# The opening of a two-layer decoder: weights issued by SyncE, first scales by Sqrt and reciprocal, constant rows moved

## The chip, the cores and the metric

The kernel runs on one core of one Trainium2 chip. The metric is the device time of one execution in microseconds; the median of several executions is compared. A profile is one more execution, recorded by the hardware profiler.

## What is computed

Two decoder blocks on x of 16 x 128 x 128 (batch, sequence, model), each with an attention, a second attention-like part on a context, and a feed-forward part, each behind a layer norm without gain and added to x. The change touches only what comes first:

```
def _layernorm(x, axis=-1, eps=1e-05):
    m = jnp.mean(x, axis=axis, keepdims=True)
    v = jnp.var(x, axis=axis, keepdims=True)
    return (x - m) / jnp.sqrt(v + eps)
...
# L0 attention: 16 heads of 8, causal
qkv = jnp.einsum('btd,de->bte', x, w_qkv)...
logits = logits + (1.0 - mask)[None, None, :, :] * big_neg
attn = jax.nn.softmax(logits, axis=-1)
...
x = x + _L0_attn_ref(_layernorm(x, axis=-1), L0_attn_w_qkv, L0_attn_w_out, L0_attn_b_out)
x = x + _L0_xattn_ref(_layernorm(x, axis=-1), ctx_768, ...)
x = x + _L0_ffn_ref(_layernorm(x, axis=-1), ...)
# the second layer follows: attention over the batch, cosine scores, a quantised feed-forward part
```

## The kernel before

The program is a row of blocks, one after another, with a barrier between them. The first is `layer0_attentions`: the two attentions of the first layer for 16 batch elements each, as one pipeline over t = 0 to 31 (self attention for t below 16, cross attention from 16). Each engine has its own instruction list, written out by hand, and every hand-over is a semaphore. The step number runs from FIRST = -4: at step t the engines normalise and transpose element t + 4, make queries and keys of t + 3, maxima of t + 2, scores and exponentials of t, and the output of t - 1. Within an engine the order is that of the list; an engine that waits holds up all that stands behind it.

The opening is what comes before and during steps -4 to -1. SyncE (`block.sync`) loads x in four quarters (L300 to L302), four batch elements each. ScalarE (`block.scalar`) issues the loads of `ident` and `signs` (L611, L612) and, by `AttentionWeights.load` (L146 to L153), of seven weights and masks; then it waits for `consts` (ident and signs), copies ident to `identb` in bf16 (L616) and makes the first `roots`: Ln (L602) and Exp with scale -0.5 (L604) of the variances of elements 0 to 3. VectorE takes the statistics of the quarter (`input_statistics`, L654 to L665), waits for the root, refines it by one Newton step of three small operations (`scales`, L672 to L676) into `rstd` and normalises element 0 (L691). TensorE waits for all weights, then transposes the normalised element (L427); ScalarE copies the result (`front_part`, L548), and so on. VectorE narrows the weights at step -4 (L163), GpSimd adds the output bias to x (L358) and multiplies the keys by head patterns (L363).

Two row blocks, `row[0]` and `row[1]` (128 x 2048 each, stored in the tiles that the profile calls over_xhi and over_xlo), hold the mask's large negative constant on a diagonal pattern; ScalarE writes them once from ident (`prepare_row`, L607), at the ends of steps -3 and -2, and SyncE later writes the maxima into one partition of each (L298). The semaphore `prepared` counts ScalarE's five constant pieces: identb, upper, side and the two row blocks. TensorE waits for three of them at step -2 (L518), SyncE for five ahead of its steps (L303). Quarters two to four of x get their statistics at steps -3, 1 and 5, their roots at steps -2, 2 and 6, and their scales at steps -1, 3 and 7. In the second half the same functions are used with k = 1.

Of the kernel before, what the change touches and what calls it, by code (L numbers as in the profile page):

```python
# [18 lines left out]
ACT = mybir.ActivationFunctionType  # L19
# [24 lines left out]
def wait(eng, sem, t, per=1, plus=0):  # L44


    value = per * t + plus
    if isinstance(value, int) and value <= 0:
        return
    eng.wait_ge(sem, value)  # L50
# [20 lines left out]
def valid(t, count):  # L71

    return not isinstance(t, int) or 0 <= t < count
# [143 lines left out]
def layer0_attentions(nc, M, d):  # L217
# [11 lines left out]
    with ExitStack() as ctx:  # L229
# [7 lines left out]
        weights = lambda t: M.cross_weights if t >= B else M.self_weights  # L237
# [12 lines left out]
        mv, rstd = sb("mv", [S, N, 2]), sb("rstd", [S, N])  # L250
# [24 lines left out]
        with nc.Block() as block:  # L275


            @block.sync
            def _(sp):
                def load_context(t):  # L280
                    wait(sp, s["front_ps"], fronts(t - 5))
                    sp.dma_start(cb[:, 0:C], d["ctx"][t - B, :, :]).then_inc(s["cload"], 16)

                def spread_rows(t):


                    p = t % 2
                    wait(sp, s["st_ps"], t, per=NG, plus=-NG)
                    if cross(t):
                        u = t - B  # L290
                        wait(sp, s["mt"], u, plus=1)
                        sp.dma_start(row[p][0:3, :].bitcast(F32), mt[0:MT, :].bitcast(F32)).then_inc(s["row"], 16)
                        wait(sp, s["l_ps"], u, per=NG, plus=-NG)
                        wait(sp, s["lt_lo"], u, plus=1)
                        sp.dma_start(floor[p][0:3, :].bitcast(F32), lt_parts[0:MT, :].bitcast(F32)).then_inc(s["lrow"], 16)
                    else:
                        wait(sp, s["back"], backs(t - 1))
                        sp.dma_start(row[p][S - 1:S, :].bitcast(F32), back[(t - 1) % 2][0:H, 0, :]).then_inc(s["row"], 16)  # L298

                for q in range(4):  # L300
                    sp.dma_start(x[:, 4 * q:4 * q + 4, :],
                                 d["x"][4 * q:4 * q + 4].rearrange("b p d -> p b d")).then_inc(s[f"x{q}"], 16)  # L302
                sp.wait_ge(s["prepared"], 5)  # L303
                for t in range(FIRST, N):
                    if valid(t + 4, N) and cross(t + 4):
                        load_context(t + 4)
                    if valid(t + 1, N):
                        spread_rows(t + 1)
                    if t == B - 2:
                        sp.wait_ge(s["floors"], 2)  # L310
                    if t == 3:
                        M.cross_weights.load(sp, d, s["cross_weights"])
                    if t >= 8:
                        load_experts(sp, M, d, s["next"], t - 8)
                    if t >= 25:
                        load_later(sp, M, d, s["later"], t - 25)
                    if 2 <= t < 18:
                        sp.wait_ge(s["blank"], 4)
                        sp.dma_start(M.slots[0:E * REGION, :].rearrange("(q n p) c -> q p n c", n=8, p=S)[t - 2],
                                     M.blank[:, :].rearrange("p (a c) -> p a c", a=1).broadcast_to([S, 8, ROW])).then_inc(s["filled"], 16)  # L320
                    if t == 18:
                        sp.dma_start(M.slots[E * REGION:, :].rearrange("(n p) c -> p n c", n=2),
                                     M.blank[:, :].rearrange("p (a c) -> p a c", a=1).broadcast_to([S, 2, ROW])).then_inc(s["filled"], 16)
                sp.wait_ge(s["next"], 16 * (5 + 2 * E))
                sp.wait_ge(s["filled"], 16 * 17)
                sp.wait_ge(s["later"], 16 * 12)
# [88 lines left out]
            def _(pe):  # L415
# [98 lines left out]
                for t in range(FIRST, N + 1):  # L514
                    if t == -3:
                        pe.wait_ge(s["masks"], 4)
                    if t == -2:
                        pe.wait_ge(s["prepared"], 3)  # L518
                    if t == 0:
                        pe.wait_ge(s["heads"], 5)  # L520
                    if t == B - 4:
                        pe.wait_ge(s["cross_prepared"], 5)
                        pe.wait_ge(s["floors"], 2)
                    if valid(t, N):
                        scores(t)
                        if cross(t):
                            floors(t, (0, 1))
                    if t >= -1:
                        back_part(t)
                    front_part(t)  # L530
                    if valid(t, N) and cross(t):
                        floors(t, (2, 3))
                    if valid(t + 2, N):
                        maxima(t + 2)
                    if -3 <= t < N:
                        values(t)

            @block.scalar
            def _(act):
# [57 lines left out]
                def roots(k, g):  # L597


                    r = slice(B * k + 4 * g, B * k + 4 * g + 4)  # L600
                    wait(act, s[f"var{k}"], g, plus=1)
                    nc.scalar.activation(log[:, r], var[:, r], ACT.Ln).then_inc(s[f"ln{k}"], 1)  # L602
                    wait(act, s[f"ln{k}"], g, plus=1)
                    nc.scalar.activation(root[:, r], log[:, r], ACT.Exp, scale=-0.5).then_inc(s[f"root{k}"], 1)  # L604

                def prepare_row(p):
# [3 lines left out]

                act.dma_start(ident[:, :], d["ident"]).then_inc(s["consts"], 16)  # L611
                act.dma_start(M.signs[:, :], d["signs"]).then_inc(s["consts"], 16)  # L612
                M.self_weights.load(act, d, s["weights"])
                act.wait_ge(s["consts"], 32)
                W = M.self_weights
                nc.scalar.activation(W.identb[:, :], ident[:, :], ACT.Copy).then_inc(s["prepared"], 1)  # L616
                roots(0, 0)
                for t in range(FIRST, N + 1):
                    if t == -2:
                        act.wait_ge(s["heads"], 4)  # L620
                    if valid(t, N):
                        exps(t, range(NG))
                    if t >= -1:
                        back_part(t)
                    if valid(t + 1, N) and cross(t + 1):
                        high_parts(t + 1)
                    if t <= N - 4:
                        front_part(t)
                    if t == -4:
                        act.wait_ge(s["weights"], 16 * W.loads)  # L630
                        nc.scalar.activation(W.upper[:, :].rearrange("p (j k) -> p j k", j=4),
                                             W.upperf[:, :].rearrange("p (a k) -> p a k", a=1).broadcast_to([S, 4, S]),
                                             ACT.Copy, scale=-BIG).then_inc(s["prepared"], 1)
                        nc.scalar.activation(W.side[:, :], W.sidef[:, :], ACT.Copy).then_inc(s["prepared"], 1)
                    if t == -3:
                        act.wait_ge(s["heads"], 4)
                    if valid(t + 3, N):
                        split_queries(t + 3)
                    if t in (-2, 2, 6):
                        roots(0, (t + 6) // 4)  # L640
                    if t in (5, 9, 13, 17):
                        roots(1, (t - 5) // 4)
                    if t in (-3, -2):
                        prepare_row(t + 3)

            @block.vector
            def _(dve):
# [19 lines left out]
                def scales(k, g):  # L667


                    r = slice(B * k + 4 * g, B * k + 4 * g + 4)  # L670
                    wait(dve, s[f"root{k}"], g, plus=1)
                    nc.vector.scalar_tensor_tensor(square[k][:, :], root[:, r], -0.5, root[:, r], ALU.mult, ALU.mult).then_inc(s[f"square{k}"], 1)  # L672
                    wait(dve, s[f"square{k}"], g, plus=1)
                    nc.vector.tensor_tensor(slope[k][:, :], square[k][:, :], var[:, r], ALU.mult).then_inc(s[f"slope{k}"], 1)
                    wait(dve, s[f"slope{k}"], g, plus=1)
                    nc.vector.scalar_tensor_tensor(rstd[:, r], slope[k][:, :], 1.5, root[:, r], ALU.add, ALU.mult).then_inc(s[f"ready{k}"], 1)  # L676

                def statistics(t):
# [56 lines left out]
                nc.vector.memset(cb[:, C:], 1.0).then_inc(s["masks"], 1)  # L735
                dve.wait_ge(s["masks"], 2)
                input_statistics(0)
                scales(0, 0)
                for t in range(FIRST, N + 1):
                    b, c = valid(t - 1, N), valid(t + 2, N)  # L740
                    if b:
# [1449 lines left out]
```

## Time and profile before

| | us |
|---|---|
| median of three runs | 806.65 (806.61, 806.65, 810.84) |
| profiled execution | 807.06 |
| its span, first to last instruction | 805.3 |
| mean granted TensorE clock, share of full | 0.868 |

A time in the profile counts from the start of the span. The profiled execution's own time is longer than its span by what lies around it. Busy times are those of PE (TensorE's matmuls), PEld (its weight loads), DVE (VectorE), ACT (ScalarE) and POOL (GpSimd); SPq and ACTq are DMA issues of SyncE and ScalarE. A bracket at the end of a timeline row gives the engine's idle time before it and what ended it.

### The profile page before, as it was taken

How to read it: one execution, taken by the hardware profiler on the slowest of the kernel's cores; microseconds unless marked ns; L12 is line 12 of the kernel's file. 1: busy time of each engine (PE TensorE's matmuls, PEld its weight loads, DVE VectorE, ACT ScalarE, POOL GpSimd, SP SyncE). 2: the span in 40 equal slices, each digit the busy share in tenths (PEclk: the TensorE clock that was granted, in tenths of full speed). 3: DMA queues.
4: the chain of work that ended last, by engine and by line, in shares of the span. 5: the costliest groups of instructions: out<-in, count | busy, mean ns of one | idle time of the engine just before them, and what ended most of it. 6: DMA issues, size and time to landing. Idle time of an engine off the chain costs nothing. (4 is left out here: it accounts for less than half of the span.)

```text
span 805.3 us, 16987 instructions
## 1 busy us (share of the span) xinstructions
PE 622.4 (77%) x6347; PEld 457.9 (57%) x6377; DVE 480.8 (60%) x1294; ACT 372.2 (46%) x801; POOL 234.0 (29%) x337
## 2 busy tenths in 40 slices
PE   4795999888999974356999913889999884875865
PEld 2453555555666543234998912667878773553554
DVE  2454554568878766742444336575756554458995
ACT  5472765768676722125444441634444423323432
POOL 3131222434444211761445560031313130230000
PEclk9898899999999995566999965999999997556797
DMA  3013243442212211115566441100000000000000
GB/s 98 2 31 90 56 105 104 108 113 71 56 38 73 68 39 48 51 55 172 202 211 213 170 105 31 53 2 2 2 2 2 2 2 1 1 0 1 13 15 26
DMA packets 53135, 48.95 MB, mean 61 GB/s; under 512 B 10331, under 2 KB 45645, under 8 KB 52797
## 3 DMA queue, kind: packets, MB, share of 16 engines
q1 hardware_dynamic: 47037, 41.09, 17.0%
q0 software_dynamic: 2496, 4.27, 1.7%
q10 hardware_dynamic: 3520, 2.50, 1.2%
q8 instruction: 51, 0.84, 0.4%
q14 instruction: 31, 0.25, 0.1%
HBM read 18.68 MB, written 15.54 MB: 42 GB/s over the span
## 5 line engine op out<-in xcount | busy, mean ns | idle before, releaser
L568 ACT ACTIVATE ptx<-bank 128x512 f32<-128x512 f32 x128 | 66.1, 602 | 99.4 <-PE bank L481 99.3
L1557 POOL COPY ptx<-over_pt 32x512 f32<-32x512 f32 x64 | 39.0, 610 | 138.6 <-DVE over_pt L1527 135.8
L1117 POOL DMA_INDIRECT results<-moe_y,moe_dest x46 | 45.3, 984 | 59.3 <-DVE moe_y L1254 51.4
L722 DVE SCALAR_TENSOR_TENSOR ptx<-ptx,bank 128x512 f32<-128x512 f32 x64 | 41.1, 684 | 25.2 <-PE bank L490 23.5
L707 DVE TENSOR_REDUCE l_m<-bank 128x4 f32<-128x512 f32 x64 | 40.9, 679 | 20.7 <-PE bank L465 20.7
L381 POOL TENSOR_TENSOR x<-x,l_back 128x128 f32<-128x128 f32 x32 | 14.6, 456 | 132.9 <-ACT l_back L581 121.8
L477 PE MATMUL bank<-ke 32*128 32x512 f32 x256 | 36.8, 641 | 19.4 <-issue 15.7
L1457 ACT ACTIVATE ke<-bank 64x512 f32<-64x512 f32 x64 | 38.0, 594 | 16.2 <-PE bank L1388 15.3
L681 DVE BATCH_NORM_STATS2 l_stats<-x 128x6 f32<-128x128 f32 x32 | 9.3, 291 | 54.6 <-POOL x L381 54.6
L707 DVE TENSOR_REDUCE l_m_raw<-bank 128x4 f32<-128x512 f32 x64 | 40.7, 674 | 0.1
L1112 POOL DMA_INDIRECT slots<-xs,moe_pos x32 | 32.3, 1010 | 28.6 <-DVE moe_pos L1197 18.6
L1431 PE MATMUL bank<-over_ot,over_wo 128*128 128x128 f32 x256 | 33.4, 285 | 6.1 <-DVE over_ot L1533 6.1
L1500 DVE COPY over_q<-bank 128x512 f32<-128x512 f32 x32 | 22.1, 691 | 24.7 <-PE bank L1388 24.7
L363 POOL TENSOR_TENSOR ke<-ke,heads 128x512 f32<-128x512 f32 x32 | 33.3, 1041 | 10.5 <-ACT ke L548 9.0
L508 PE MATMUL bank<-ptx,ke 128*32 128x128 f32 x1024 | 34.6, 276 | 2.3 <-DVE ptx L722 2.2
L1431 PEld LDWEIGHTS bank<-over_ot,over_wo 128*128 128x128 f32 x256 | 30.3, 194 | 8.1 <-DVE over_ot L1533 7.0
L508 PE MATMUL bank<-ptx,head_ones 128*32 128x128 f32 x1024 | 33.9, 273 | 0.0
L1040 ACT ACTIVATE moe_h<-bank,ptx 128x256 f32<-128x256 f32 x48 | 19.7, 471 | 28.6 <-PE bank L962 28.5
L727 DVE RECIPROCAL l_rden<-bank 128x128 f32<-128x128 f32 x32 | 30.4, 950 | 3.5 <-PE bank L508 3.5
L1421 PE MATMUL bank<-ptx,over_v 128*64 128x128 f32 x512 | 31.5, 276 | 0.0
L1421 PEld LDWEIGHTS bank<-ptx,over_v 128*64 128x64 f32 x512 | 27.6, 137 | 5.4 <-issue 4.8
L508 PEld LDWEIGHTS bank<-ptx,ke 128*32 128x32 f32 x1024 | 26.1, 109 | 7.1 <-issue 3.6
(344 smaller groups left out, 1636.0 us busy)
## 6 DMA issues: line engine op xcount, KB each, us to landing
slots<-blank SPq DMA_DIRECT2D x16, 528.0 KB, 4.7
ptx<-w SPq DMA_DIRECT2D x12, 578.0 KB
ke<-w SPq DMA_DIRECT2D x11, 578.0 KB, 3.3
w<-in_w SPq DMA_DIRECT2D x16, 256.0 KB
moe_xb<-slots SPq DMA_DIRECT2D x23, 132.0 KB
x<-in_x SPq DMA_DIRECT2D x4, 256.0 KB, 5.3
w<-results SPq DMA_DIRECT2D x4, 256.0 KB, 5.8
w<-results ACTq DMA_DIRECT2D x4, 256.0 KB, 5.6
```

The lines of the kernel that those rows point to most:

```text
L363: nc.gpsimd.tensor_tensor(kxx[t % 2][:, :, :], front[(t - 3) % 4][:, 1, :].rearrange("p (a k) -> p a k", a=1).broadcast_to([128, 4, S]), M ...
L477: nc.tensor.matmul(score_bank[g][:, :], k[r, :], qxx[t % 4][r, :, :].rearrange("p j q -> p (j q)"), start=True, stop=False, skip_group_che ...
L508: mm = nc.tensor.matmul(pv_bank[32 * g:32 * g + 32, part * S:(part + 1) * S], w, probs[t % 2][:, g, j * S:(j + 1) * S], start=(j == 0), st ...
L568: nc.scalar.activation(probs[t % 2][:, g, :], score_bank[g][:, :], ACT.Exp, scale=SCALE0).then_inc(s["probs"], 1)
L707: nc.vector.tensor_reduce(mx[:, 4 * g:4 * g + 4], top_bank[g][:, :].rearrange("p (j k) -> p j k", j=4), AX.X, ALU.max, negate=True).then_i ...
L722: nc.vector.scalar_tensor_tensor(probs[t % 2][:, g, :], probs[t % 2][:, g, :], 1.0, floor_bank[g][:, :], ALU.min, ALU.max).then_inc(s["cli ...
L1112: nc.gpsimd.indirect_dma_start(M.slots, bass.IndirectOffsetOnAxis(pos[:, k, 4 * q + j:4 * q + j + 1], 0), M.xs[:, 4 * q + j, :], None).the ...
L1117: nc.gpsimd.indirect_dma_start(M.results, bass.IndirectOffsetOnAxis(dest[j % 4][:, n:n + 1], 0), y[j % 4][:, n, :], None, bounds_check=2 * ...
L1421: mm = nc.tensor.matmul(o_bank[r // 4][j:j + 64, r % 4 * S:(r % 4 + 1) * S], v[t % 3][:, h // 8, h % 8 * HB:(h % 8 + 1) * HB], ptx[t % 2][ ...
L1431: mm = nc.tensor.matmul(y_bank[:, 0:S], wo[:, r, :], ot[t % 2][:, r, :], start=r == 0, stop=r == PAIR - 1)
L1457: nc.scalar.activation(ke[h, r, j, :], ring[at_block(t, r, 1) % 3][h, :], ACT.Copy).then_inc(s["ke"], 1)
L1557: nc.gpsimd.tensor_copy(ptx[t % 2][r, :, r], pt[t % 2][r, :, :]).then_inc(s["spread"], 1)
```

## The change

SyncE issues the seven weights between the first and the second quarter of x; ScalarE keeps only ident and signs. ScalarE's first work is row block 0, then Sqrt of the first four variances, then identb; row block 1 is written at the end of step -1. VectorE's first scales are the reciprocal of that root, with no Newton step. Since the first set of roots no longer counts on `ln0`, `square0` and `slope0`, the waits on these use plus=k. TensorE waits for four pieces of `prepared` at step -2; SyncE waits for four ahead of its steps and for the fifth at step 0.

```diff
-                for q in range(4):
+                def load_input(q):
                     sp.dma_start(x[:, 4 * q:4 * q + 4, :],
                                  d["x"][4 * q:4 * q + 4].rearrange("b p d -> p b d")).then_inc(s[f"x{q}"], 16)
-                sp.wait_ge(s["prepared"], 5)
+
+                load_input(0)
+                M.self_weights.load(sp, d, s["weights"])
+                for q in range(1, 4):
+                    load_input(q)
+                sp.wait_ge(s["prepared"], 4)
                 for t in range(FIRST, N):
+                    if t == 0:
+                        sp.wait_ge(s["prepared"], 5)
...
                     if t == -2:
-                        pe.wait_ge(s["prepared"], 3)
+                        pe.wait_ge(s["prepared"], 4)
...
-                    wait(act, s[f"ln{k}"], g, plus=1)
+                    wait(act, s[f"ln{k}"], g, plus=k)
...
-                M.self_weights.load(act, d, s["weights"])
                 act.wait_ge(s["consts"], 32)
                 W = M.self_weights
+                prepare_row(0)
+                act.wait_ge(s["var0"], 1)
+                nc.scalar.activation(root[:, 0:4], var[:, 0:4], ACT.Sqrt).then_inc(s["root0"], 1)
                 nc.scalar.activation(W.identb[:, :], ident[:, :], ACT.Copy).then_inc(s["prepared"], 1)
-                roots(0, 0)
...
-                    if t in (-3, -2):
-                        prepare_row(t + 3)
+                    if t == -1:
+                        prepare_row(1)
...
-                    wait(dve, s[f"square{k}"], g, plus=1)
+                    wait(dve, s[f"square{k}"], g, plus=k)
...
-                    wait(dve, s[f"slope{k}"], g, plus=1)
+                    wait(dve, s[f"slope{k}"], g, plus=k)
...
                 input_statistics(0)
-                scales(0, 0)
+                dve.wait_ge(s["root0"], 1)
+                nc.vector.reciprocal(rstd[:, 0:4], root[:, 0:4]).then_inc(s["ready0"], 1)
```

## Rows read from the trace of the kernel before

**Rows 1.** The page's part 4, the chain that ended last, by engine:
```profile
...
DVE 7%; PE 1%; issue 1%; ACT 0%; DVEq 0%
...
```

**Rows 2.** Timeline, first 12 us: start, length (us), engine, line, operation, [idle before <-releaser].
```profile
...
0.74 2.08 SPq L301 DMA_DIRECT2D x<-in_x  x4
...
1.78 0.52 ACTq L146 DMA_DIRECT2D self_wide_q<-in_self_wq  x1
...
4.52 0.87 DVE L654 BATCH_NORM_STATS2 l_stats<-x 128x6 f32<-128x128 f32 x4 [3.47 <-DMA x<-in_x]
5.03 0.46 ACTq L153 DMA_DIRECT2D self_bo<-in_self_bo  x1
5.18 0.23 POOL L340 TENSOR_SCALAR copies<-signs 128x2 f32<-128x2 f32 x1 [2.39 <-DMA signs<-in_signs]
...
5.52 1.28 ACT L616 ACT_TABLE_LOAD   x1 [5.52 <-issue]
...
8.66 1.28 ACT L604 ACT_TABLE_LOAD   x1
9.95 0.21 ACT L604 ACTIVATE l_root<-l_log 128x4 f32<-128x4 f32 x1
10.19 0.16 DVE L672 SCALAR_TENSOR_TENSOR l_square<-l_root 128x4 f32<-128x4 f32 x1 [4.29 <-ACT l_root L604]
...
10.78 0.35 DVE L691 TENSOR_SCALAR l_xn<-x,l_mv,l_rstd 128x128 f32<-128x128 f32 x1
...
11.28 0.45 PE L427 MATMUL bank<-ident,l_xn 128*128 128x128 f32 x1 [11.28 <-DVE l_xn L691]
...
```

**Rows 3.** Transfers issued in the first 40 us: KB, us to landing.
```profile
...
x<-in_x SPq DMA_DIRECT2D x4, 256.0 KB, 5.3
...
ident<-in_ident ACTq DMA_DIRECT2D x1, 64.0 KB, 3.3
...
self_bo<-in_self_bo ACTq DMA_DIRECT2D x1, 64.0 KB, 5.5
signs<-in_signs ACTq DMA_DIRECT2D x1, 1.0 KB, 3.9
...
```

**Rows 4.** Line 301, the four loads of x: spread of the landing.
```profile
...
DMA to landing us min/median/max: 3.7/5.3/7.5
```

**Rows 5.** Timeline, 12 to 36 us, same columns as rows 2:
```profile
...
12.03 0.87 DVE L654 BATCH_NORM_STATS2 l_stats<-x 128x6 f32<-128x128 f32 x4
...
14.12 0.29 DVE L698 COPY ke<-bank 128x128 f32<-128x128 f32 x1 [0.75 <-PE bank L498]
...
15.40 1.89 ACT L607 ACTIVATE over_xhi<-ident 128x2048 fp32r<-128x2048 f32 x1
...
19.74 2.48 DVE L707 TENSOR_REDUCE l_m<-bank 128x4 f32<-128x512 f32 x4 [4.27 <-PE bank L465]
...
31.89 2.07 ACT L568 ACTIVATE ptx<-bank 128x512 f32<-128x512 f32 x4 [6.22 <-PE bank L481]
...
```

**Rows 6.** Timeline around ScalarE's table load at line 1027:
```profile
...
309.41 0.30 ACT L1048 ACTIVATE moe_before<-moe_upperf 128x128 bf16<-128x128 f32 x1
309.73 1.28 ACT L1027 ACT_TABLE_LOAD   x1
...
311.73 0.23 ACT L1027 ACTIVATE moe_p<-moe_z 128x32 f32<-128x32 f32 x1 [0.72 <-DVE moe_z L1169]
...
```

**Rows 7.** Groups by line and form, ScalarE and VectorE: count, busy us, mean ns.
```profile
...
L1090 ACT ACTIVATE root<-rstd 128x4 f32<-128x4 f32 x4 | 0.8, 206 | 17.7 <-DVE rstd L1269 17.7
...
L1274 DVE RECIPROCAL rstd<-root 128x4 f32<-128x4 f32 x4 | 0.7, 170 | 0.3 <-ACT root L1090 0.3
...
```

**Rows 8.** Stretch 24 to 25 us (granted clock after POOL), then timeline, line 465:
```profile
24.00:25.00 1.00, 1.00 (x7) 0.21 (x8) 0.00 (x0) 0.97 (x4) 0.56 (x1) 0.50 0.00 0
...
24.79 2.09 PE L465 MATMUL bank<-ke 32*128 32x512 f32 x8
...
34.89 1.14 PE L465 MATMUL bank<-ke 32*128 32x512 f32 x8
...
```

## The prediction

> **What bounds the kernel now.** I read first the chain that ended last [rows 1]: its shares sum to about 9% of the span, all in the last block of the program. It can't be followed back to the opening, so the opening has to be read. What carries a gain of the opening to the end is the order of the work itself: one core, one stage after another, and each pair step of the first layer waits for the one before.
>
> The second view is the timeline of the first 12 us [rows 2]. The reader is to follow one chain there. The first quarter of x has landed when VectorE starts its statistics at 4.52. ScalarE issues nine transfers of its own until 5.03 + 0.46 = 5.49 and starts its first table load at 5.52. Then come the copy to identb, the load for Ln, Ln, the load for Exp (8.66) and Exp (9.95), which leaves root at 10.16. VectorE starts the square at 10.19, two more small operations follow, the first normalisation starts at 10.78 and TensorE's first transpose at 11.28. The square's row says that VectorE sat idle for 4.29 ahead of it, and for root. So the opening is bound by ScalarE: by its issues until 5.49, then by three table loads of 1.28 and three short ACTIVATEs.
>
> The third view is the list of transfers of the first 40 us [rows 3], which gives the landing: ident 0.74 + 3.3 = 4.04, signs 1.23 + 3.9 = 5.13 (GpSimd starts on signs at 5.18, [rows 2]), the last weight, the bias row, 5.03 + 5.5 = 10.53. TensorE waits for all seven weights ahead of its first transpose; they were there 0.7 us before it ran. That is the second thing in line, close behind the first.
>
> **The change, part by part.**
>
> *Weights to SyncE.* ScalarE drops seven issues, from 1.78 to 5.49 [rows 2]: 3.7 us of its time, but only what lies behind the landing of signs at 5.13 counts. After the change ScalarE waits for ident and signs, issued as before; I take 5.18, when GpSimd passed the same two. SyncE issues x's first quarter at 0.74 and the weights from 0.74 + 0.52 = 1.26 (four issues of x take 2.08). From the first weight to the last was 5.03 - 1.78 = 3.25, so the bias row goes out at 4.5, 0.5 earlier than now. Landing: with ident's 3.3 it is there at 7.8, with its own 5.5 of today at 10.0. I take 8.7, nearer to the lower end, since x's other three quarters (768 KB) now go out after the weights and not beside them.
>
> The Trainium skill, "DMA: Bandwidth & Descriptors", section "Queues, rings and completion order", says that SyncE's and ScalarE's queues are rings on the same 16 engines, served in turns, and that each ring is taken in order. By that rule the bias row is at the lower end, near 7.8, and the sum below stays 804.7; by its own row of today, 10.0, it would be 805.5. The trace fits the rule: 64 KB needed 3.3 us as ident, early, and 5.5 us as the bias row, in the crowd [rows 3].
>
> x's second quarter is issued at about 5.0, behind seven weights, not at 1.26. Its landing then lies between 5.0 + 3.7 = 8.7 and 5.0 + 7.5 = 12.5 [rows 4]; with the median 5.3 it is 10.3. Its statistics started at 12.03 before, and after them VectorE still idled 0.75 for TensorE [rows 5]. Moved 2 us ahead, they are wanted at 10.0, and a landing is harmless until 10.8. I cost it at nothing; the upper end costs 1.7. Quarters three and four are not read until steps 1 and 5.
>
> *The first table load.* The row block is now the first ACTIVATE. Does its table load wait for ident and signs, or run ahead? Before, it came right behind the last issue and doesn't tell. A later one does [rows 6]: ScalarE ended a copy at 309.71, loaded the table for Exp at 309.73, was done at 311.01, and the ACTIVATE then sat 0.72 for VectorE. The load didn't wait with its ACTIVATE. So after the change the load should run from about 1.8 to 3.1, hidden under the transfers. If it does wait, it costs 1.28.
>
> *Row block ahead of the roots.* 128x2048, 1.89 us [rows 5]: 5.18 to 7.07. This is added to the path that sets the start.
>
> *Square root for Ln and Exp.* A load of 1.28 (7.08 to 8.36) and Sqrt on 128x4, 0.21 [rows 7]: root at 8.57. Gone are the identb copy ahead of it, a load, Ln, a load and Exp. No further load is added later: the roots of the second quarter begin with a load of Ln in either version. If the table of the copy served Sqrt as well, 1.28 more would go; Sqrt has its own load in the later stages, so I give this little.
>
> *Reciprocal.* 128x4 takes 0.17 [rows 7], in place of three operations from 10.19 to 10.78. With the 0.03 of a hand-over: 8.60 to 8.80, then the normalisation, and TensorE 0.50 after its start, as before (10.78 to 11.28): 9.30. The weights (8.7) are there by then, the identb copy (0.31) now runs behind the Sqrt, hidden under the normalisation and the transpose.
>
> *Row blocks out of steps -3 and -2.* They held ScalarE from 15.40 and again for 1.9 us after the roots, and with them its copies of the front. But neither copy is what the next step waits for: TensorE's products for the maxima ran on to 19.7, and VectorE's four reductions, which waited 4.27 for them, took 2.48 more [rows 5]. Removing the two blocks there moves nothing on that path: 0. The second block now comes at step -1, in ScalarE's 6.22 us of idling ahead of the first exponentials [rows 5], which cover its 1.9. If that cover were gone it would cost up to 1.9.
>
> *Waits.* Those on ln, square and slope with k in place of 1 count one increment fewer for the first set, which no longer gives any: 0. TensorE waits for four prepared pieces instead of three, all done by step -4: 0. SyncE's wait for the fifth stands at step 0, before a row transfer that needs ScalarE's copy of that step anyway: 0.
>
> **The sum.** 11.28 - 9.30 = 2.0 us earlier start; the rest 0. The profiled execution took 807.06 (span 805.3 and 1.8 around it), 0.4 above the median of 806.65. So 805.1 for such an execution and 804.7 for the median.
>
> **The rivals.**
>
> *A second bound takes over.* Either the weights land at 10.0 and TensorE starts about 0.1 later, at 10.1 (gain 1.2), or the first table load waits for the transfers (gain 2.0 - 1.28 = 0.7). For it: the last weight was only 0.7 ahead. Against: [rows 6] for the load, less competition for the weights. 805.4 to 806.0.
>
> *Not what it says: the second quarter of x replaces the wait.* At 12.5 the statistics delay VectorE by 1.7, and 0.3 is left: 806.3. Beyond 12.8 the change loses. For it: the slowest of the four transfers took 7.5. Against: that one competed with the weights.
>
> *Better than the opening.* TensorE's clock was granted at half, 1.2 GHz, in stretches such as around 24 us [rows 8], behind VectorE's reductions, for which TensorE had waited; the same eight matmuls took 2.09 there and 1.14 ten us later. A stretch costs 0.95 by these rows alone, twice that if the rest of the step's products slow as much; I take 1.4. If the shift spares one or two of these stretches near the opening: 803.3 to 801.9.
>
> *Slower.* The same mechanism, other sign: an earlier start meets the granted clock otherwise, in the first steps. One stretch more leaves a gain of 0.6, two cost 0.8 net (807.5); it decides from the second. For it: one of the three runs of before was 810.84, 4.2 above the others, so such losses occur with no change at all. Against: the idle gaps ahead of the drops, VectorE's reductions, keep their lengths, and no part of the change touches them.
>
> The Trainium skill, "TensorE: Matmul & The Clock Gate", section "What's actually happening", says that the slow start depends on where the first matmul falls and differs from run to run. By that rule both of the last two can happen; the trace of one execution can't show which.
>
> **How the numbers follow.** Forecast 804.7: 0.52, own range 804.2 to 805.2. Second bound: 0.20. Second quarter of x: 0.06. Better: 0.12. Slower: 0.10. The range from 803.0 to 806.9 takes in the first three and about half of the clock cases, 0.89 on paper; it is kept that wide as the landing times are bounds, not knowledge. What a measurement of this kernel can tell from no change is about 0.5%, 4.0 us: below 802.6 or above 810.7. The forecast and its two milder rivals are all within. Faster takes two slow stretches spared, half of that case, 0.06; slower takes four or more stretches or a disturbed median, 0.04; the same 0.90.
>
> **What would show it.** Right: no table load of ScalarE between 3.1 and 5.2, the row block starting near 5.2, one table load between it and Sqrt, the first transpose near 9.3, the first exponentials near 29.9 in place of 31.89, and every later stage some 2 us earlier. Wrong in a step: the first load at 5.2 (the load waits); the transpose well after the normalisation (weights); statistics of the second quarter past 10.8 with a wait on x; half clock in other slices than before; ScalarE still in the second row block when the first scores are there.

## The result and the profile after

The change makes the kernel a little faster: 805.31 us in the median against 807.48, and over the pairs of runs a ratio of 0.9962 with a 95% interval of 0.9947 to 0.9977, that is 3.1 us less, between 1.9 and 4.3; the medians differ by 2.2. The profiled execution took 805.42 (span 803.6, granted clock 0.866) against 807.06. The same kernel taken a second time gave 0.9959, 0.9936 to 0.9981.

The timeline of the changed kernel, 0 to 36 us, with the columns of [rows 2]; the rows answer to those of [rows 2] and [rows 5], and the two of line 472 to those of line 465 in [rows 8]:

```profile
...
1.79 1.28 ACT L614 ACT_TABLE_LOAD   x1 [1.79 <-issue]
...
4.00 0.87 DVE L662 BATCH_NORM_STATS2 l_stats<-x 128x6 f32<-128x128 f32 x4 [2.95 <-DMA x<-in_x]
4.15 0.43 SPq L153 DMA_DIRECT2D self_bo<-in_self_bo  x1
4.62 1.53 SPq L301 DMA_DIRECT2D x<-in_x  x3
...
4.93 1.91 ACT L614 ACTIVATE over_xhi<-ident 128x2048 fp32r<-128x2048 f32 x1 [1.85 <-DMA signs<-in_signs]
...
6.86 1.28 ACT L624 ACT_TABLE_LOAD   x1
8.15 0.21 ACT L624 ACTIVATE l_root<-l_var 128x4 f32<-128x4 f32 x1
...
8.39 0.18 DVE L747 RECIPROCAL l_rstd<-l_root 128x4 f32<-128x4 f32 x1 [3.04 <-ACT l_root L624]
8.61 0.34 DVE L699 TENSOR_SCALAR l_xn<-x,l_mv,l_rstd 128x128 f32<-128x128 f32 x1
...
9.10 0.45 PE L434 MATMUL bank<-ident,l_xn 128*128 128x128 f32 x1 [9.10 <-DVE l_xn L699]
...
9.85 0.86 DVE L662 BATCH_NORM_STATS2 l_stats<-x 128x6 f32<-128x128 f32 x4
...
17.55 2.48 DVE L715 TENSOR_REDUCE l_m<-bank 128x4 f32<-128x512 f32 x4 [4.28 <-PE bank L472]
...
20.55 0.63 PE L430 MATMUL bank<-ke,self_wq 128*128 128x128 f32 x2
...
23.46 1.99 PE L472 MATMUL bank<-ke 32*128 32x512 f32 x8
23.57 1.89 ACT L614 ACTIVATE over_xlo<-ident 128x2048 fp32r<-128x2048 f32 x1
...
25.55 2.48 DVE L715 TENSOR_REDUCE l_m<-bank 128x4 f32<-128x512 f32 x4 [4.45 <-PE bank L472]
...
30.69 2.06 ACT L575 ACTIVATE ptx<-bank 128x512 f32<-128x512 f32 x4 [5.23 <-PE bank L488]
...
33.48 1.14 PE L472 MATMUL bank<-ke 32*128 32x512 f32 x8
...
```

Two more rows of the kernel before, which answer to those at 20.55 and 25.55:

```profile
...
22.64 0.39 PE L423 MATMUL bank<-ke,self_wq 128*128 128x128 f32 x2
...
26.96 2.48 DVE L707 TENSOR_REDUCE l_m<-bank 128x4 f32<-128x512 f32 x4 [3.67 <-PE bank L465]
...
```

The transfers issued in the changed kernel's first 40 us, as in [rows 3]:

```profile
...
x<-in_x SPq DMA_DIRECT2D x4, 256.0 KB, 4.6
...
self_bo<-in_self_bo SPq DMA_DIRECT2D x1, 64.0 KB, 4.0
signs<-in_signs ACTq DMA_DIRECT2D x1, 1.0 KB, 3.7
...
```

What to see. ScalarE's first table load runs at 1.79, ahead of the data; the row block starts at 4.93, when signs has landed (3.7 after its issue, it was 3.9); one load, Sqrt, reciprocal, and the first transpose stands at 9.10 where 11.28 stood. The bias row was issued at 4.15 and landed 4.0 later, at 8.15: no wait for it. x's second quarter was no wait either: VectorE went from the normalisation at 9.59 straight to the statistics at 9.85. The stretch from the first transpose to the first reductions is as long as before, 8.45 (9.10 to 17.55) against 8.46 (11.28 to 19.74). Behind it the two executions part. It is not the second maxima's products, which took 1.99 against 2.09, but the small products ahead of them: that with the query weights took 0.63 at 20.55, and 0.39 at 22.64 in the kernel before. So the second reductions start only 1.4 ahead, at 25.55 against 26.96, and the first exponentials at 30.69, only 1.2 ahead of 31.89. The second row block sits at 23.57 in ScalarE's pause, of which 5.23 are left.

The lead at later points of the same two traces: the last reciprocal of the first layer's two attentions starts at 298.63 against 299.42, 0.8 ahead, and the end is 1.7 ahead. So the lead of 2.2 was neither kept nor simply lost; it went up and down by about 1 on the way.

### The profile page after: what moved, and what is told of

Same layout as the page of the kernel before. It is cut to its first block and busy times, and to the rows that moved or that the text cites. A ratio compares the mean times of both kernels' runs of the same rounds, so it can differ in the third digit from the quotient of the medians.

```text
span 803.6 us, 16984 instructions
## 1 busy us (share of the span) xinstructions
PE 626.1 (78%) x6347; PEld 459.3 (57%) x6377; DVE 480.2 (60%) x1292; ACT 370.8 (46%) x799; POOL 233.6 (29%) x337
```

## Experiments

All ratios are to the kernel before, run on the same chip; a difference in us is the ratio's distance from 1 times the median of before there. The three series ran on three chips, so kernels of different series are compared by these ratios.

### The parts by themselves

**Weights alone.** The kernel before with SyncE's part of the diff and ScalarE's `M.self_weights.load(act, ...)` gone; roots and row blocks as before.

```diff
-                for q in range(4):
-                    sp.dma_start(x[...], ...)
+                load_input(0)
+                M.self_weights.load(sp, d, s["weights"])
+                for q in range(1, 4):
+                    load_input(q)
...
-                M.self_weights.load(act, d, s["weights"])
```

> The kernel before with one part of the change: SyncE issues the weights, the rest as before. Theory A (the time follows TensorE's first transpose, and the weights' seven issues on ScalarE held it): table load at 1.8 behind the two remaining issues, identb at 4.95, loads and roots until 8.27, three small operations, first transpose at 9.4 against 11.28 before and 9.10 in the full change; so about 1.9 us of gain, nearly all of the full change. Rival B (Sqrt, the reciprocal and the moved row blocks carry it): first transpose after 10.3, gain under 1.

Measured: 0.9970 (0.9952 to 0.9987), 2.4 us less. Its timeline has identb at 5.05, the root of Exp at 8.19 and the first transpose at 9.51:

```profile
...
5.05 0.31 ACT L620 ACTIVATE self_identb<-ident 128x128 bf16<-128x128 f32 x1 [1.98 <-DMA signs<-in_signs]
...
8.19 0.20 ACT L609 ACTIVATE l_root<-l_log 128x4 f32<-128x4 f32 x1
...
9.51 0.45 PE L432 MATMUL bank<-ident,l_xn 128*128 128x128 f32 x1 [9.51 <-DVE l_xn L695]
...
```

1.8 of the 2.2 us of the start come from this part alone. The other two parts, Sqrt with the reciprocal and the row block ahead of it, nearly cancel: together 0.4.

**Sqrt and reciprocal alone.** Weights stay on ScalarE, row blocks where they were.

```diff
-                roots(0, 0)
+                act.wait_ge(s["var0"], 1)
+                nc.scalar.activation(root[:, 0:4], var[:, 0:4], ACT.Sqrt).then_inc(s["root0"], 1)
...
-                scales(0, 0)
+                dve.wait_ge(s["root0"], 1)
+                nc.vector.reciprocal(rstd[:, 0:4], root[:, 0:4]).then_inc(s["ready0"], 1)
```

> The kernel before with Sqrt and reciprocal alone; weights on ScalarE, row blocks where they were. Theory A: root at 8.6 and scales at 8.85, but the last weight lands at 10.5, so the first transpose is held by the weights at about 10.6; gain 0.7. Rival B: first transpose at 9.4, gain 1.9, the weights are no bound.

Measured: 0.9986 (0.9970 to 1.0002), 1.1 us less, not clear of none. The timeline shows why: the element is normalised at 9.59 and TensorE still starts at 11.36, released by the bias row.

```profile
...
5.50 0.69 ACTq L153 DMA_DIRECT2D self_bo<-in_self_bo  x1
...
6.22 1.28 ACT L616 ACT_TABLE_LOAD   x1 [6.22 <-issue]
...
9.59 0.35 DVE L692 TENSOR_SCALAR l_xn<-x,l_mv,l_rstd 128x128 f32<-128x128 f32 x1
...
11.36 0.45 PE L427 MATMUL bank<-ident,l_xn 128*128 128x128 f32 x1 [11.36 <-DMA self_bo<-in_self_bo]
...
```

So the weights were the second thing in line, as the prediction had it, and this part is worth little without the other. The first of the rows says why it was 11.36 and not the 10.6 expected: ScalarE's last issue started at 5.50 here and took 0.69, and its first table load came at 6.22, not 5.52.

**Row blocks alone.** Both blocks at the end of step -1 in the kernel before; SyncE waits for `prepared` at steps -1 and 0.

```diff
-                    if t in (-3, -2):
-                        prepare_row(t + 3)
+                    if t == -1:
+                        prepare_row(0)
+                        prepare_row(1)
```

> The kernel before with both row blocks written at the end of step -1, in ScalarE's pause, and nothing else. Theory A: first transpose at 11.3 and first exponentials at 31.9 as before, gain 0. Rival B (ScalarE's copies of the front, held 1.15 and 0.5 by the blocks, carry part of the gain): first exponentials 0.5 to 1.2 earlier and as much off the time.

Measured: 0.9992 (0.9973 to 1.0011), no difference. ScalarE's copy of the front at step -2 came 4.8 us after the first transpose instead of 5.9 (17.21 - 11.28 in the kernel before), yet the reductions followed it at the same distance as ever (8.46):

```profile
...
11.70 0.45 PE L428 MATMUL bank<-ident,l_xn 128*128 128x128 f32 x1 [11.70 <-DVE l_xn L693]
...
16.52 0.49 ACT L549 ACTIVATE ke<-bank 128x384 f32<-128x384 f32 x1 [0.59 <-PE bank L428]
...
20.16 2.48 DVE L709 TENSOR_REDUCE l_m<-bank 128x4 f32<-128x512 f32 x4 [4.28 <-PE bank L466]
...
32.53 2.06 ACT L569 ACTIVATE ptx<-bank 128x512 f32<-128x512 f32 x4 [3.30 <-PE bank L482]
...
```

In this trace, then, ScalarE's freed copies moved nothing up to the reductions. The time agrees, but its interval alone would still allow a gain of 2.2 us.

**Row block 0 back, Sqrt first.** The full change with Sqrt as ScalarE's first work and row block 0 at the end of step -3; TensorE waits for three prepared pieces at step -2, as before.

```diff
-                act.wait_ge(s["consts"], 32)
...
-                prepare_row(0)
                 act.wait_ge(s["var0"], 1)
                 nc.scalar.activation(root[:, 0:4], var[:, 0:4], ACT.Sqrt).then_inc(s["root0"], 1)
+                act.wait_ge(s["consts"], 32)
...
-                    if t == -1:
-                        prepare_row(1)
+                    if t in (-3, -1):
+                        prepare_row((t + 3) // 2)
```

> The full change, but Sqrt is ScalarE's first work, and row block 0 goes back to the end of step -3. Theory A: Sqrt at 5.35 behind its table load at 1.8, scales at 5.8; now the weights bind: the bias row lands at 8.15, first transpose at 8.2 to 8.3, 0.85 ahead of the full change; 3.0 off the time of before. Rival B: the block in step -3 costs about 1 again, no gain over the full change. Rival C (the granted clock, not the start, decides the sum): the first exponentials are not ahead by the same 0.85.

Measured: 0.9954 (0.9938 to 0.9971), 3.7 us less. The root is there at 5.7 and the element normalised at 6.3, but TensorE starts at 8.80, held by the bias row, which took 4.6 here:

```profile
...
5.49 0.20 ACT L622 ACTIVATE l_root<-l_var 128x4 f32<-128x4 f32 x1 [2.41 <-DVE l_var L672]
...
5.94 0.35 DVE L698 TENSOR_SCALAR l_xn<-x,l_mv,l_rstd 128x128 f32<-128x128 f32 x1
...
8.80 0.45 PE L434 MATMUL bank<-ident,l_xn 128*128 128x128 f32 x1 [8.80 <-DMA self_bo<-in_self_bo]
...
```

The block's 1.9 us ahead of the roots was on the path, but only 0.3 us of it counted in these two traces, because the weights come right behind. In the times the step from 3.1 or 3.3 to 3.7 us is inside the intervals.

### The bound behind: weights awaited where they are used

**Weights split.** The kernel just shown, with three more semaphores for the weights: TensorE's wait ahead of the first transpose is gone, VectorE waits for the query and key weights, GpSimd for the bias row, TensorE for the rest at steps -3 and 1; x's second quarter goes out ahead of the output weight, and its statistics stand at step -2.

```diff
+                M.self_weights.load(sp, d, s["weights"], lambda: load_input(1), s["keys"], s["bias"], s["outer"])
-                for q in range(1, 4):
+                for q in range(2, 4):
...
-                            pool.wait_ge(s["weights"], 16 * M.self_weights.loads)
+                            pool.wait_ge(s["bias"], 16)
...
-                pe.wait_ge(s["weights"], 16 * M.self_weights.loads)
...
+                    if t == 1:
+                        pe.wait_ge(s["outer"], 16)
...
+                    if t == -3:
+                        pe.wait_ge(s["weights"], 16 * M.self_weights.loads)
...
-                        dve.wait_ge(s["weights"], 16 * M.self_weights.loads)
+                        dve.wait_ge(s["keys"], 32)
...
-                    if t in (-3, 1, 5):
+                    if t in (-2, 1, 5):
```

> The fourth kernel, with TensorE no longer waiting for all seven weights ahead of its first transpose: each weight is awaited where it is used, the bias row goes out ahead of the output weight and x's second quarter ahead of that, and the second quarter's statistics stand at step -2. Theory A (the time follows the first transpose): normalised element at 6.3, first transpose at 6.4, 2.7 ahead of the full change and 2.4 ahead of the fourth kernel; 5.0 to 5.5 off the time of before. Rival B (a transfer of x or a weight is awaited next): first transpose at 6.4, but the first reductions less than 1.5 ahead of the full change's 17.55. Rival C (the clock): reductions 2.5 ahead, first exponentials not.

Measured: 0.9925 (0.9898 to 0.9952), 6.0 us less than before, 3.3 under the changed kernel's median in the same series (799.42 against 802.72); six of its seven runs lie below eleven of the other's twelve.

```profile
...
6.50 0.45 PE L442 MATMUL bank<-ident,l_xn 128*128 128x128 f32 x1 [6.50 <-DVE l_xn L709]
...
14.94 2.48 DVE L725 TENSOR_REDUCE l_m<-bank 128x4 f32<-128x512 f32 x4 [3.14 <-PE bank L480]
...
27.67 2.06 ACT L586 ACTIVATE ptx<-bank 128x512 f32<-128x512 f32 x4 [5.22 <-PE bank L496]
...
```

The first transpose is 2.6 ahead of the changed kernel's in its first profile, the reductions 2.6 and the exponentials 3.0. The waits, the order of the loads and the place of the statistics changed together here, and their shares were not taken apart. Over these kernels the time follows the first transpose: starts of 11.3 to 11.7, 9.51, 9.1 to 9.4, 8.80 and 6.50 go with 0.7 to 1.1 (neither clear of nothing), 2.4, 3.1 to 3.3, 3.7 and 6.0 us. In every one the time fell by 0.6 to 1.4 us more than the first transpose moved from 11.28, also in the two where it came no earlier. Each excess is inside its interval; where it comes from is not shown.

### The clock in the first steps

**The changed kernel again**, unaltered.

> The changed kernel once more, unaltered, for the spread of its profile and a second interval. Theory A: first transpose again near 9.1, gain again 2 to 3. Theory C (which of the first steps run at half clock differs from run to run): first transpose the same within 0.2, but the first exponentials, 30.69 in the first profile, differ by up to 1.4.

Measured: 0.9959 (0.9936 to 0.9981). Its timeline:

```profile
...
9.40 0.45 PE L434 MATMUL bank<-ident,l_xn 128*128 128x128 f32 x1 [9.40 <-DVE l_xn L699]
...
22.54 2.09 PE L472 MATMUL bank<-ke 32*128 32x512 f32 x8
...
27.35 1.14 PE L484 MATMUL bank<-ke 32*128 32x512 f32 x8 [1.99 <-DVE l_m L715]
...
29.02 2.06 ACT L575 ACTIVATE ptx<-bank 128x512 f32<-128x512 f32 x4 [3.89 <-PE bank L488]
...
```

It started 0.3 later than the first profile of the same kernel and reached the exponentials 1.7 earlier. The products differ: those of the first scores (line 484) took 1.14 here and 1.69 there, the second maxima's reductions began 24.72 here and 25.55 there. The last reciprocal of the first layer starts at 295.56 here, 298.63 there. So two executions of one program lie 1.7 us apart after the first steps and 3 us apart at the end of the attentions.

**The kernel before again**, one execution.

> The kernel before once more, unaltered, one look. ScalarE's nine issues of the opening took until 5.49 in the first profile; if their length differs from run to run, the first transpose comes after 11.28 here (11.4 to 11.9), and the mean start that the change removes is later than the 11.28 of the prediction. Otherwise 11.28 within 0.1.

```profile
...
5.54 1.28 ACT L616 ACT_TABLE_LOAD   x1 [5.54 <-issue]
...
11.29 0.45 PE L427 MATMUL bank<-ident,l_xn 128*128 128x128 f32 x1 [11.29 <-DVE l_xn L691]
...
```

First transpose at 11.29, as in the first profile; the exponentials at 32.46, 0.6 later. The expectation of a later start was not met in this execution. In the two other kernels with the same issues on ScalarE the first load does stand later, at 5.95 and 6.22. Over the four traces the mean is 5.81, 0.3 after the 5.52 of the prediction's row; but both traces of the kernel before itself have it at 5.52 and 5.54. SyncE's issues of the same weights took 0.43 to 0.51 in every trace.

**Unused multiplications ahead of the first transpose.** The changed kernel with TensorE kept at work from 1.06 on.

```diff
+                pe.wait_ge(s["masks"], 1)
+                for n in range(24):
+                    nc.tensor.matmul(M.bank[5][:, 0:S], m[:, :], m[:, :], start=True, stop=True)
                 pe.wait_ge(s["consts"], 32)
```

> The changed kernel with 24 additional 128x128 multiplications of a zeroed tile on TensorE from about 1.0 on, ahead of the first transpose (their result is not used). Theory C (half clock in the first steps costs about as much as the whole change gives): the first transpose stays at 9.1, its products run at the full clock, the products for the first maxima take 1.14 in place of 2.09 and the first reductions come about 1.8 earlier, near 15.7; 1 to 2 off the time. Rival (the opening is bound by the other engines): reductions within 0.5 of 17.55, no gain. If the additional products stay at half clock, they end near 11.3 and cost 2.

Measured: 0.9957 (0.9936 to 0.9979), the same as without them.

```profile
...
1.06 6.97 PE L521 MATMUL bank<-l_m 128*128 128x128 f32 x48 [1.06 <-DVE l_cb L746]
...
9.58 0.31 PE L434 MATMUL bank<-ident,l_xn 128*128 128x128 f32 x1 [1.55 <-DVE l_xn L702]
...
15.43 2.09 PE L472 MATMUL bank<-ke 32*128 32x512 f32 x8
...
```

The first transpose took 0.31 in place of 0.45, which fits a higher clock behind the additional work. But it didn't hold: TensorE had been without work for 1.55 ahead of the first transpose, the granted clock went from 1.00 (9 to 10 us) over 0.87 to 0.50 (11 to 13 us), and the maxima's products took 2.09 as before. The expectation, reductions near 15.7, missed; they came at 17.54.

**The same, and in the gaps.** As above, and 8 more at the end of steps -2 and -1, where TensorE waits for VectorE's reductions.

```diff
                     if -3 <= t < N:
                         values(t)
+                    if t in (-2, -1):
+                        for n in range(8):
+                            nc.tensor.matmul(M.bank[5][:, 0:S], ident[:, :], ident[:, :], start=True, stop=True)
```

> As the kernel before it in this list, and 8 more unused multiplications of ident at the end of TensorE's steps -2 and -1, while it would wait for VectorE's reductions. Theory C: full clock from the first transpose on to step 0, reductions near 15.7 and 22.2, first exponentials about 4 ahead of 30.69, near 26.7; 3 to 5 off the time of the changed kernel. Rival: the same reductions as without the additional work, or later by what it holds TensorE.

Measured: 0.9903 (0.9873 to 0.9933), 7.8 us less than before, 4.7 under the changed kernel's median in the same series; all six of its runs lie below all twelve of the other's.

```profile
...
1.06 7.09 PE L521 MATMUL bank<-l_m 128*128 128x128 f32 x48 [1.06 <-DVE l_cb L749]
...
9.16 0.30 PE L434 MATMUL bank<-ident,l_xn 128*128 128x128 f32 x1 [1.01 <-DVE l_xn L705]
...
13.76 1.14 PE L472 MATMUL bank<-ke 32*128 32x512 f32 x8
...
24.86 2.06 ACT L581 ACTIVATE ptx<-bank 128x512 f32<-128x512 f32 x4 [2.68 <-PE bank L488]
...
```

The maxima's products took 1.14, the exponentials started at 24.86, 5.8 ahead of the first profile of the changed kernel and 4.2 ahead of the second. The granted clock reads full in every 3 us stretch from 3 to 36. In the first profile of the changed kernel it reads full up to 27 as well, so what tells the two apart there is the length of the products.

**In the gaps alone.** The changed kernel with the 8 at steps -2 and -1, none ahead.

> The changed kernel with the 8 unused multiplications at the end of steps -2 and -1 only, none ahead of the first transpose. Theory C: the first steps run at half as before (first reductions 17.5), and the clock stays full from about 18 on; first exponentials near 27.8 to 28.2, about 1.5 to 2 off the changed kernel's time. Rival (the work ahead of the first transpose is what keeps the clock): first exponentials as in the changed kernel, 29.0 to 30.7.

Measured: 0.9915 (0.9884 to 0.9946), 6.9 us less than before.

```profile
...
15.53 1.92 PE L472 MATMUL bank<-ke 32*128 32x512 f32 x8
...
17.70 1.95 PE L546 MATMUL bank<-ident 128*128 128x128 f32 x16
...
21.89 1.14 PE L472 MATMUL bank<-ke 32*128 32x512 f32 x8
...
27.42 2.06 ACT L578 ACTIVATE ptx<-bank 128x512 f32<-128x512 f32 x4 [2.68 <-PE bank L488]
...
```

Up to the first maxima the products run at half pace (1.92), then at full (1.14); exponentials at 27.42. So the work in the gaps gives most of the gain, with no engine held by it: the next step's wait is on VectorE. The exponentials came 3.3 and 1.6 ahead of the changed kernel's two profiles; by the ratios the time is 3.6 to 3.8 less than the changed kernel's, against the 1.5 to 2 expected. The two kernels were not run in one series, and the interval here ends at 0.9946 where those of the changed kernel begin at 0.9947 and 0.9936.

**Start and clock together.** The split weights, 15 multiplications ahead of the first transpose and 8 in each of the two gaps.

> The two gains together: weights awaited where they are used, 15 unused multiplications ahead of the first transpose and 8 at the end of steps -2 and -1. If start and clock are two causes, they add: first transpose at 6.5, reductions near 12.7, first exponentials near 22.5 against 24.9 with the unused multiplications alone; 10 to 11 off the time of before (about 1.3%). If they are one, no more than the 7.8 of the kernel with the unused multiplications alone.

Measured: 0.9890 (0.9858 to 0.9921), 8.9 us less than before, short of the 10 to 11 that two gains would add up to; its interval overlaps that of the two kernels above, so it can't be called faster than they are. By the medians it is 7.4 less, hardly more than the 7.2 of the gaps alone on the same chip. The exponentials start at 22.64, 2.2 ahead of the kernel with unused multiplications alone, as expected. That lead is gone by 182 us. TensorE's timeline there, first of this kernel, then of the one without the split:

```profile
...
182.34 0.33 PE L445 MATMUL bank<-ident,l_cb 128*128 128x128 f32 x1 [1.48 <-DMA l_cb<-in_ctx]
...
```

```profile
...
182.19 0.33 PE L437 MATMUL bank<-ident,l_cb 128*128 128x128 f32 x1 [0.48 <-DMA l_cb<-in_ctx]
...
```

At the same instant in both, 182.2 to 182.3, the transpose of a context tile waits for its transfer, 1.48 in the one that was ahead and 0.48 in the other. The two profiled executions say that the load of the context, behind the experts' weights in SyncE's queue, takes over there; which transfer holds it was not tried. The same transpose waits for its transfer in the two kernels compared too, 0.46 at 190.21 before and 0.80 at 188.97 after the change, so a part of a lead can be lost at this place in any of them.

## Why the prediction held, and where it missed

**What bounds the opening.** Right, and in the right order: ScalarE's issues first (the weights alone gave 1.8 of 2.2 us), the last weight next (Sqrt alone ended on the bias row, 11.36).

**Terms of the sum.** The table load ran ahead of its data, as [rows 6] had suggested, at 1.79. The row block took 1.91 for 1.89, load and Sqrt 1.28 and 0.21, the reciprocal 0.18 for 0.17. Missed: signs landed 0.25 earlier than taken in the first profile (0.06 later in the second), and SyncE's issues took 0.43 to 0.49 in place of 0.52 to 0.55, so that the weights were there at 8.15 and not 8.7. With these the first transpose came at 9.10, and 9.40 in the second profile, for a forecast of 9.30.

**The landing of the bias row.** It took 4.0 from its issue, nearer to the forecast's lower end of 3.3 than to the upper of 5.5, but not at it. Over the kernels that keep this order it took 3.9 to 4.6, against 5.4 to 5.8 with the weights on ScalarE. The Trainium skill, "DMA: Bandwidth & Descriptors", section "Queues, rings and completion order", says that each ring is taken in order. The trace agrees: x's later quarters stand behind the bias row in SyncE's ring here, and it landed earlier than with x beside it.

**Edits costed at nothing.** The row blocks out of steps -3 and -2: nothing in the trace of the kernel with that part alone; its time, 0.9992, would still allow up to 2.2 us. The second quarter of x: no wait. The second row block: inside the pause.

**The step in doubt: "11.28 - 9.30 = 2.0 us earlier start; the rest 0."** The start was about right, 2.2 and 1.9 in the two profiles. By the medians the time fell by 2.2, by the ratios by 3.1 and 3.3; 2.0 lies inside both intervals, near the lower end. So that the rest is 0 in the mean is neither shown nor refuted. The excess over the start, 0.6 to 1.4 us in every kernel up to the split weights, stays open. Slower issues of ScalarE may hold a part of it, but the two profiles of the kernel before start at 11.28 and 11.29. One stretch at half clock spared, the case that the prediction called better than the opening, would give 3.4 and fits the ratios too; against it, the two kernels whose first transpose came no earlier show the same excess. The forecast's 804.7 also stood on a median of three runs, 806.65, where seventeen gave 807.48; this shift and a gain near the forecast put the result at 805.31.

**The step that missed: "every later stage some 2 us earlier."** In the profiled pair the lead went from 2.2 to 1.2 in the first steps, as equal products took 0.63 in one and 0.39 in the other; the first exponentials, forecast near 29.9, came at 30.69 and at 29.02. "Half clock in other slices than before", which the prediction named as a sign of being wrong in a step, is what the trace shows: the granted clock is 0.52 from 24 to 27 in the kernel before and 1.00 in the changed one, which has 0.77 from 27 to 30. That the clock sets these lengths is argued from products that take twice as long, and from the unused multiplications, with which they stay short; where the 0.63 was taken the granted clock reads full.

**The rivals.** A second bound took over only when the path was cut further (8.80, on the bias row). The clock, which the prediction had as a rival at 1.4 a stretch, is worth more than the change itself when it is held on purpose: short products in all first steps gave 4.7 us on top of it. What it gives or takes on average without that work, the runs leave open. The Trainium skill, "TensorE: Matmul & The Clock Gate", section "What's actually happening", says that the slow start differs from run to run. The two profiles of the changed kernel agree, with exponentials at 30.69 and 29.02.

## What to carry to other kernels

Where an engine both issues the first transfers and has the first arithmetic, moving the issues to an idle engine can be most of what an opening has to give, and the landing of the last transfer tells how soon the next bound comes (here 10.53 against a start of 11.28). A wait for a whole set of loads costs as much as its last member: awaiting each where it is used, with a load and a piece of work moved to fit, gave 2 to 3 us more. Where TensorE waits on another engine in a pipeline's first steps, compare the lengths of equal products in the trace; when they double, work in the gap may be worth more than anything moved in the opening.

## What the runs showed of the hardware that was not expected

- Sixteen small unused multiplications, in two gaps where TensorE would have waited for VectorE, took 4 us of work and made an 800 us program some 3.7 us faster than without them (0.9915 against 0.9962 and 0.9959, the intervals of the second pair overlap a little); with 24 more ahead of the first transpose the difference is clear (4.7 us in one series).
- The granted clock reads full from 9 to 18 us in the profiles of the unfilled kernels, while the maxima's products there take 2.09 (at 15.45 in the changed kernel), as long as where it reads half (0.50 at 24.79 in the kernel before). In the opening the column does not tell the pace of the products; their length does.
- ScalarE's last two issues of a row of nine took between 0.45 and 1.08 each, differing from run to run; the same weights issued by SyncE took 0.43 to 0.51 each in every trace.
